# Last layer: GpSimd's turns of gathers wait for TensorE's signals in place of VectorE's

## The chip, the cores and the metric

The kernel runs on one core of a Trainium2 chip. The metric is device time in microseconds (us) of one execution, the median of several runs. The engines are TensorE (PE in the profile, with PEld for its weight loads), VectorE (DVE), ScalarE (ACT), GpSimd (POOL) and SyncE (SP). Each runs its own list of instructions in the order written; they meet through semaphores, which an instruction raises when it is done and on which another waits.

## The reference

Four graph layers on 2708 nodes with 128 features and one adjacency matrix `adj` (some eight neighbours to a row, the diagonal included), each followed by a layernorm of the sum with its input. Only the last one is touched:

```
s = x @ msg_w[:, :D].T
d = x @ msg_w[:, D:].T
messages = gelu(s[:, None, :] + d[None, :, :] + msg_b)
aggregated = einsum('ijd,ij->id', messages, adj)
new_feats = concat([x, aggregated], -1) @ upd_w.T + upd_b
h = gelu(new_feats) + x
x = layernorm(x + layernorm(h) * ln_w + ln_b)
```

Where `adj` is zero a message counts for nothing, so a row needs `d` of its neighbours alone.

## The kernel before

The rows lie in 22 blocks of 128 (the last has 20). Layers 0 to 2, and the search for each row's neighbours, take the first 415 us. By then a row has seven neighbours in slots (their row numbers in `IX`, their weights in `T8`) with its diagonal as an eighth; what is over goes to lists, four tiles of 128 entries for each pair of blocks.

The last layer works in 11 turns (`NG3`); turn g has blocks 2g and 2g+1. Its rows of `d` lie in DRAM (`near3`, in the profile `near`), and GpSimd fetches them with indirect DMAs, 128 rows in one: four into `Go` for the list tiles, then seven into `G3` for each of the two blocks, 18 a turn (11 in the last, whose block 21 has no neighbours beyond its own diagonal). All of them are issued by `gather`, so every one has line L950.

What the engines do in turn g, in the order written:

- VectorE adds the own share to the listed messages (`listed_before_gelu`, L1858, signal `v_opre`), does the same for the first block (`before_gelu`), prepares M for the lists of turn g+3 (L1750, L1751), weighs and sums the block's messages (`aggregate`, L1881 and L1884, signal `v_agg`), updates and normalizes the rows of turn g-1 (`update`, L1800 to L1814), does `before_gelu` for the second block, builds `A` for turn g+1 (`list_to_rows`, L1773, which first waits for `p_sums` of turn g, as `A` has one buffer), sums the second block, and takes the list of turn g+2 from PSUM (`take_list`, L1759 to L1767, whose last instruction casts the row numbers `IO` and signals `v_list`).
- TensorE sorts the entries of turn g+2 into lists (`lists`, tiles E and M, signal `p_list`), sums the listed messages over A (`aggregate_listed`, tiles A and msgo, signal `p_sums`), adds each block's sum to it (`aggregate`, tiles ident and agg, signal `p_agg`), puts up the own share of turn g+1, and multiplies the sums by the update's weights (`new_features`, tiles u2T_s and aggS, signal `p_nf`).
- ScalarE does the gelus of the messages (L1180, L1176), the square roots of the layernorms (L1197), the copy of the sums from PSUM (`aggregated`, L1186, after both blocks' `p_agg`) and the gelu of the new features (`features`, L1192, after `p_nf`).
- GpSimd only gathers. Its turn g starts when list g is there (`v_list`) and, as `Go` has two buffers, when turn g-2's `Go` was read (`v_opre`). `G3` has six buffers; block n's gathers wait for the sum of block n-3 (`v_agg`, `LEAD3` = 3).

Of the kernel before, what the change touches and what calls it, by code (L numbers as in the profile page):

```python
# [43 lines left out]
LEAD3 = 3  # L44
# [39 lines left out]
def build(nc, x, xT, adj, adjT, w0, w0T, a0, w1T, b1, w2, w2T, a2, wsT, wdT, msg_b, u1T, u2T, upd_b, ln_w, ln_b, out):  # L84
# [17 lines left out]
    with ctx:  # L102
# [3 lines left out]
        def sem(name):  # L106
            return ctx.enter_context(nc.semaphore(name))
# [4 lines left out]
        def rn(n):  # L112
            return P if n < NB - 1 else LAST
# [182 lines left out]
        p_agg, p_opre, p_sums, p_nf = sem("p_agg"), sem("p_opre"), sem("p_sums"), sem("p_nf")  # L296
# [11 lines left out]
        v_h, v_out, v_s, v_pre, v_agg, v_opre = sem("v_h"), sem("v_out"), sem("v_s"), sem("v_pre"), sem("v_agg"), sem("v_opre")  # L308
# [609 lines left out]
        def _(pool):  # L918
# [30 lines left out]
            def gather(dst, table, index, signal):  # L949
                pool.indirect_dma_start(out=dst, out_offset=None, in_=table,  # L950
                                        in_offset=bass.IndirectOffsetOnAxis(ap=index, axis=0)).then_inc(signal, 16)
# [51 lines left out]
            pool.wait_ge(s_n3, 16 * len(GROUPS2))  # L1003
            for g in range(NG3):
                pool.wait_ge(v_list, g + 1)
                if g >= 2:
                    pool.wait_ge(v_opre, g - 1)
                for k in range(CAP):
                    gather(Go[:, g % 2, k, :], near3[:, :], IO[:, g, k:k + 1], s_go[g % 2])
                for n in range(2 * g, min(2 * g + 2, NB - 1)):  # L1010
                    if n < LEAD3:
                        pool.wait_ge(c_d, len(GROUPS2))
                    else:
                        pool.wait_ge(v_agg, n - LEAD3 + 1)
                    for k in range(TOP):
                        gather(G3[0:rn(n), n % QUEUE3, k, :], near3[:, :], IX[0:rn(n), n, k:k + 1], s_g[n % QUEUE3])

# [930 lines left out]
```

## Time and profile before

| what | us |
| --- | --- |
| median of 3 runs | 758.64 (758.6 to 759.57) |
| the profiled execution: its own time | 757.0 |
| its span in the trace | 755.2 |
| GpSimd's first gather of the last layer | 415.29 |
| VectorE's turns 0 to 10 begin (L1858) | 444.09, 460.26, 506.01, 527.26, 561.26, 582.52, 619.82, 641.06, 678.54, 698.57, 723.81 |
| busy of the span: PE, DVE, ACT, POOL | 57%, 64%, 39%, 44% |

The page gives each engine's busy time, the idle time before each group of instructions and what ended it. A releaser called "remote" or "issue" means that the trace shows nothing that the engine would still have to wait for: what it waited for had, by the records, been done before. The timeline lists instructions by start time, with the idle time of their engine before them in brackets.

### The profile page before, as it was taken

The numbers are of one execution on the slowest core, as the hardware profiler recorded it, in microseconds if no ns is written. First come the engines' busy times: TensorE is split into PE (matmuls) and PEld (weight loads), VectorE is DVE, ScalarE is ACT, GpSimd is POOL, SyncE is SP. The second block draws the span as 40 slices with busy tenths as digits, with TensorE's granted clock in tenths as the row PEclk, the third lists the DMA queues.
The fourth block names the chain that finished last, engine by engine and source line by source line (L and its number), as shares of the span: only waits on it lengthen the run. The fifth ranks groups of instructions, "written<-read, shape, count | busy, mean of one in ns | idle before, by whom it ended". The sixth has DMA issues, their size and how long they took to land.

```text
span 755.2 us, 6625 instructions
## 1 busy us (share of the span) xinstructions
PE 428.9 (57%) x1945; PEld 260.4 (34%) x1945; DVE 483.9 (64%) x1467; ACT 298.1 (39%) x356; POOL 334.5 (44%) x492
## 2 busy tenths in 40 slices
PE   5221259999899999999427945052243133225131
PEld 4121234444446554545416734031232122212020
DVE  2654649988558599325455669179669559558564
ACT  2664763479535259955313012112212112213231
POOL 5222406655502255200370747627737727727600
PEclk9655557999999999999855977566767757757655
DMA  8999977999502249910222111202202202202200
GB/s 333 405 422 428 385 277 278 345 423 427 238 0 75 75 170 405 423 55 15 79 66 64 49 36 53 59 14 56 60 21 59 53 21 60 53 24 59 49 14 7
DMA packets 29964, 115.81 MB, mean 153 GB/s; under 512 B 8492, under 2 KB 16902, under 8 KB 21158
## 3 DMA queue, kind: packets, MB, share of 16 engines
q1 hardware_dynamic: 19970, 76.84, 26.0%
q0 software_dynamic: 9952, 38.49, 15.9%
q8 instruction: 16, 0.26, 0.1%
q14 instruction: 26, 0.21, 0.1%
HBM read 111.15 MB, written 4.16 MB: 153 GB/s over the span
## 4 chain that ended last, share of the span: by engine, by line
PE 37%; DVE 24%; DMA 12%; issue 10%; another core or an unknown queue 10%; ACT 5%; SPq 0%; DVEq 0%; ACTq 0%
PE ps L122 36%; DMA ring<-in_adjT_dram 10%; DVE agg L1884 4%; DVE G L1881 2%; DMA rows<-in_adj_dram 2%; DVE G L1869 2%; DVE A L1773 1%; DVE M L1751 1%; ACT G L1176 1%; DVE st L1787 1%; DVE t L1805 1%; DVE Mh L1750 1%; DVE t L1808 1%; DVE yo L1814 1%
## 5 line engine op out<-in xcount | busy, mean ns | idle before, releaser
L950 POOL DMA_INDIRECT G<-near,IX x147 | 139.8, 951 | 44.8 <-issue 44.8
L122 PE MATMUL ps<-ident,agg 128*128 128x128 f32 (+1 forms) x44 | 13.9, 410 | 190.3 <-DVE agg L1884 168.2
L122 PE MATMUL ps<-ring,hwu 128*128 128x512 f32 (+3 forms) x264 | 112.2, 578 | 1.0 <-ACT hwu L1043 1.0
L122 PE MATMUL ps<-ring,xT_s 128*128 128x512 f32 (+1 forms) x264 | 105.9, 545 | 0.0
L950 POOL DMA_INDIRECT Go<-near,IO x44 | 42.8, 972 | 90.8 <-DVE IO L1767 59.3
L1534 DVE FIND_INDEX8 I<-V,rows 128x8 uint32<-128x452 f32 (+1 forms) x132 | 81.5, 622 | 0.0
L1544 DVE MAX8 V<-rows 128x8 f32<-128x452 f32 (+1 forms) x132 | 79.4, 615 | 0.8
L122 PEld LDWEIGHTS ps<-ident,agg 128*128 128x128 f32 (+1 forms) x44 | 9.2, 255 | 195.6 <-DVE agg L1884 171.8
L122 PEld LDWEIGHTS ps<-ring,hwu 128*128 128x128 f32 (+1 forms) x264 | 50.2, 200 | 62.5 <-issue 61.3
L1050 ACT ACTIVATE binT<-ring 128x2708 bf16<-128x2708 f32 (+1 forms) x22 | 54.0, 2455 | 32.6 <-PE ps L122 28.6
L1035 ACT ACTIVATE binT<-ring 128x2708 bf16<-128x2708 f32 (+2 forms) x22 | 52.7, 2407 | 30.8 <-DMA ring<-in_adjT_dram 30.8
L122 PE MATMUL ps<-E,M 128*128 128x273 f32 (+2 forms) x192 | 53.9, 441 | 17.0 <-DVE IO L1767 10.5
L122 PEld LDWEIGHTS ps<-ring,xT_s 128*128 128x128 f32 x264 | 44.9, 190 | 42.2 <-issue 42.1
L966 POOL DMA_DIRECT2D rows<-in_adj_dram x18 | 10.8, 598 | 104.7 <-DVE I L1534 98.3
L122 PE MATMUL ps<-u,binT 128*128 128x4 bf16 (+1 forms) x484 | 18.1, 167 | 65.2 <-ACT binT L1035 65.2
L1126 ACT ACTIVATE binT<-ring 128x2708 bf16<-128x2708 f32 (+1 forms) x22 | 53.8, 2445 | 2.3 <-DMA ring<-in_adjT_dram 2.2
L950 POOL DMA_INDIRECT G<-near2f,WIX x22 | 21.5, 979 | 67.6 <-DMA near2f<-hwu 61.2
L122 PEld LDWEIGHTS ps<-E,M 128*128 128x128 f32 x192 | 39.8, 229 | 29.8 <-issue 22.3
L1773 DVE TENSOR_SCALAR A<-iota,erow,entry 128x256 f32<-128x256 f32 x44 | 15.3, 410 | 43.0 <-remote 42.9
L1197 ACT ACTIVATE std<-mv,eps 128x2 f32<-128x2 f32 x22 | 6.5, 296 | 87.9 <-issue 40.1
L975 POOL TENSOR_TENSOR look<-places,posf 128x336 f32<-128x336 f32 (+1 forms) x22 | 16.5, 748 | 53.3 <-DVE posf L1563 53.3
L1884 DVE TENSOR_REDUCE agg<-G 128x128 f32<-128x1024 f32 x21 | 39.5, 1879 | 0.7
(262 smaller groups left out, 827.7 us busy)
## 6 DMA issues: line engine op xcount, KB each, us to landing
ring<-in_adjT_dram SPq DMA_DIRECT2D x46, 1354.0 KB, 18.9
rows<-in_adj_dram POOLq DMA_DIRECT2D x17, 1354.0 KB, 9.3
rows<-in_adj_dram SPq DMA_DIRECT2D x4, 1354.0 KB, 26.5
G<-near,IX POOLq DMA_INDIRECT x147
xT_s<-in_xT_dram SPq DMA_DIRECT2D x1, 1354.0 KB, 6.3
out_dram<-yo SPq DMA_DIRECT2D x21, 64.0 KB
near2f<-hwu SPq DMA_DIRECT2D x5, 256.0 KB
near<-pd SPq DMA_DIRECT2D x4, 256.0 KB
```

The source lines that it names most:

```text
L122: return pe.matmul(dst, lhsT, rhs, start=start, stop=stop, skip_group_check=True)
L950: pool.indirect_dma_start(out=dst, out_offset=None, in_=table, in_offset=bass.IndirectOffsetOnAxis(ap=index, axis=0)).then_inc(signal, 16)
L975: lk.done(pool.tensor_tensor(look[0:r, :, :], places[0:r, :].unsqueeze(1).broadcast_to([r, TOP, SEGS * 8]), posf[0:r, n, :].unsqueeze(2).b ...
L1035: act.activation(binT[0:rn(j), q % 2, 0:w], ring[0:rn(j), j % RING, 0:w], ACT.Sign).then_inc(c_sg, 1)
L1050: act.activation(binT[0:rn(j), p % 2, :], ring[0:rn(j), j % RING, :], ACT.Sign).then_inc(c_sg, 1)
L1126: act.activation(binT[0:rn(j), j % 2, :], ring[0:rn(j), j % RING, :], ACT.Relu, scale=-1.0, accum_out=negs[0:rn(j), j:j + 1]).then_inc(c_n ...
L1534: return dve.max_index(I64[0:rn(n), n % 2, 8 * s:8 * s + 8], V64[0:rn(n), n % 2, 8 * s:8 * s + 8], segment(n, s))
L1544: dve.max(V64[0:rn(n), n % 2, 8 * s:8 * s + 8], segment(n, s)).then_inc(v_max, 1)
L1773: last = dve.tensor_scalar(A[:, k, :], iota[:, 0:2 * P], erow[:, g, k:k + 1], entry[:, g, k, 1:2], ALU.is_equal, ALU.mult)
L1869: dve.tensor_tensor(G3[0:r, q, 0:TOP, :], G3[0:r, q, 0:TOP, :], own.unsqueeze(1).broadcast_to([r, TOP, D]), ALU.add).then_inc(v_pre, 1)
L1881: few.done(dve.tensor_tensor(at, at, slot_weights[0:r, n, :].unsqueeze(2).broadcast_to([r, TOP + 1, D]), ALU.mult))
L1884: dve.tensor_reduce(agg[0:r, n % 2, :], at.rearrange("p k d -> p d k"), AX.X, ALU.add).then_inc(v_agg, 1)
```

## The change

Two waits of GpSimd are put on other signals; nothing else is different, and every engine's instructions stand in the order of before. At the start of a turn g, GpSimd waited (from turn 2 on) until VectorE had read the listed rows of turn g-2 (`v_opre`). Now it waits, from turn 1 on, until TensorE has summed the listed messages of turn g-1 (`p_sums`). Ahead of block n (from block 3 on) it waited until VectorE had summed block n-3 (`v_agg`); now until TensorE has added that sum to the others (`p_agg`, the next step of the same block).

```
@@ block of GpSimd, last layer
             for g in range(NG3):
                 pool.wait_ge(v_list, g + 1)
-                if g >= 2:
-                    pool.wait_ge(v_opre, g - 1)
+                if g:
+                    pool.wait_ge(p_sums, g)
                 for k in range(CAP):
                     gather(Go[:, g % 2, k, :], near3[:, :], IO[:, g, k:k + 1], s_go[g % 2])
                 for n in range(2 * g, min(2 * g + 2, NB - 1)):
                     if n < LEAD3:
                         pool.wait_ge(c_d, len(GROUPS2))
                     else:
-                        pool.wait_ge(v_agg, n - LEAD3 + 1)
+                        pool.wait_ge(p_agg, n - LEAD3 + 1)
                     for k in range(TOP):
                         gather(G3[0:rn(n), n % QUEUE3, k, :], near3[:, :], IX[0:rn(n), n, k:k + 1], s_g[n % QUEUE3])
```

## Rows read from the trace of the kernel before

**Rows 1.** Page, costliest groups: operation and count, busy, mean ns, idle before, releaser

```profile
L950 POOL DMA_INDIRECT G<-near,IX x147 | 139.8, 951 | 44.8 <-issue 44.8
```

**Rows 2.** Waits, 445 to 755 us: who waited for whom, us, times, longest

```profile
POOL Go L950 <- DVE IO L1767: 59.3, 5, 13.8
DVE A L1773 <- remote: 42.9, 4, 15.7
```

**Rows 3.** Windows, one period of two turns: stretch, length, engines' busy time, granted clock, DMA share

```profile
561.60:620.20 58.60, 19.45 (x69) 13.97 (x70) 40.59 (x85) 13.38 (x19) 34.22 (x37) 0.67 0.18 45
```

**Rows 4.** Timeline, GpSimd: start, length, operation, idle before it and releaser

```profile
415.29 0.97 POOL L950 DMA_INDIRECT Go<-near,IO  x1 [18.17 <-DMA near<-pd]
...
444.45 0.94 POOL L950 DMA_INDIRECT Go<-near,IO  x1 [6.95 <-DVE IO L1767]
...
502.99 0.94 POOL L950 DMA_INDIRECT Go<-near,IO  x1 [13.75 <-DVE IO L1767]
...
561.62 1.15 POOL L950 DMA_INDIRECT Go<-near,IO  x1 [11.63 <-DVE IO L1767]
...
584.33 0.94 POOL L950 DMA_INDIRECT Go<-near,IO  x1 [0.30 <-issue]
...
605.55 0.94 POOL L950 DMA_INDIRECT G<-near,IX  x1 [0.30 <-issue]
...
620.18 1.15 POOL L950 DMA_INDIRECT Go<-near,IO  x1 [13.69 <-DVE IO L1767]
...
678.90 1.15 POOL L950 DMA_INDIRECT Go<-near,IO  x1 [13.30 <-DVE IO L1767]
...
701.63 0.94 POOL L950 DMA_INDIRECT Go<-near,IO  x1 [0.30 <-issue]
```

**Rows 5.** Timeline, all engines, turns 4 and 5 (GpSimd's gathers left out)

```profile
561.26 0.69 DVE L1858 TENSOR_TENSOR msgo<-Go,ownL 128x512 f32<-128x512 f32 x1
...
565.69 1.89 PE L122 MATMUL ps<-A,msgo 128*128 128x256 f32 x8
...
579.43 0.80 PE L122 MATMUL ps<-ident,agg 128*128 128x128 f32 x2 [10.26 <-issue]
...
582.52 0.69 DVE L1858 TENSOR_TENSOR msgo<-Go,ownL 128x512 f32<-128x512 f32 x1
582.82 0.38 ACT L1192 ACTIVATE hh<-ps 128x256 f32<-128x256 f32 x1 [2.18 <-PE ps L122]
...
586.65 1.89 PE L122 MATMUL ps<-A,msgo 128*128 128x256 f32 x8
...
592.52 0.42 DVE L1807 TENSOR_TENSOR t<-t,lnw_b 128x256 f32<-128x256 f32 x1 [0.34 <-DVE t L1805]
...
612.25 1.38 DVE L1773 TENSOR_SCALAR A<-iota,erow,entry 128x256 f32<-128x256 f32 x4 [8.13 <-remote]
```

**Rows 6.** Timeline, VectorE: the same late starts in other turns

```profile
440.84 0.76 DVE L1759 COPY listed<-ps 128x580 f32<-128x580 f32 x1 [7.26 <-remote]
...
495.05 1.38 DVE L1773 TENSOR_SCALAR A<-iota,erow,entry 128x256 f32<-128x256 f32 x4 [15.75 <-remote]
...
553.69 1.38 DVE L1773 TENSOR_SCALAR A<-iota,erow,entry 128x256 f32<-128x256 f32 x4 [10.87 <-remote]
...
670.96 1.38 DVE L1773 TENSOR_SCALAR A<-iota,erow,entry 128x256 f32<-128x256 f32 x4 [8.13 <-remote]
```

**Rows 7.** Timeline, TensorE around turn 0, and ScalarE in turns 9 and 10

```profile
429.16 5.63 PE L122 MATMUL ps<-E,M 128*128 128x128 f32 x32
...
450.76 1.89 PE L122 MATMUL ps<-A,msgo 128*128 128x256 f32 x8
...
719.68 1.06 ACT L1176 ACTIVATE G<-G 128x1024 f32<-128x1024 f32 x1 [4.01 <-remote]
...
727.76 0.38 ACT L1192 ACTIVATE hh<-ps 128x256 f32<-128x256 f32 x1 [2.59 <-PE ps L122]
```

**Rows 8.** One line's instructions: L1773, count, ns min/median/max, first and last start

```profile
L1773 DVE TENSOR_SCALAR A<-iota,erow,entry x44: 394/406/490, 432.2 to 718.9; 128x256 f32<-128x256 f32 x44
```

More of the change, by code:

```diff
@@ L1005, in _ @@
                 pool.wait_ge(v_list, g + 1)
-                if g >= 2:
-                    pool.wait_ge(v_opre, g - 1)
+                if g:
+                    pool.wait_ge(p_sums, g)
                 for k in range(CAP):
@@ L1013, in _ @@
                     else:
-                        pool.wait_ge(v_agg, n - LEAD3 + 1)
+                        pool.wait_ge(p_agg, n - LEAD3 + 1)
                     for k in range(TOP):
```

## The prediction

> **What bounds the kernel now.** Read the waits first, then the timeline of one period. From 445 us on GpSimd waits five times, 59.3 us in all, for the list of row numbers that VectorE makes, and VectorE waits four times, 42.9 us in all, ahead of A, for something "remote" [rows 2]. In the window of a period no engine is full: of 58.6 us VectorE works 40.6, GpSimd 34.2, TensorE 19.5, and the DMA engines are busy 18% of the time [rows 3]. So neither work nor bytes set the end; a loop of waits does.
>
> The timeline shows the loop. GpSimd issues a turn of 18 gathers at 951 ns each and 0.30 between them [rows 1, 4], goes straight on with the next turn (584.33, idle 0.30), and then stands still for some 13 us until VectorE has the next list [rows 4]. VectorE reaches A of the turn at about 604.1 (612.25 less its idle 8.13) and starts it only at 612.25. What A waits for is `p_sums`, and those matmuls had ended at 588.54 (586.65 and 1.89) [rows 5]. The signal thus came 23.7 us after its work. That is what "remote" means here.
>
> What holds it? Compare the late starts with the start of GpSimd's run of gathers. 612.25 is 50.6 us after 561.62; 553.69 is 50.7 after 502.99; 495.05 is 50.6 after 444.45; 670.96 is 50.8 after 620.18: each time a run of 36 gathers [rows 4 to 6]. In the first turn of the layer 440.84 is 25.55 after 415.29, a run of 18. So all five come at 1.406 to 1.42 us per gather issued, while the gathers are issued each 1.25. My reading, a mechanism inferred and not seen: each gather leaves about 0.16 us of work behind, and while that backlog lasts signals of TensorE and, less, of VectorE are held; it is cleared some 0.16 us per gather after the last one. Not all are held, and not from the start: `p_nf` of turn 4 led to hh at 582.82 with no delay, 21.2 us into the run; what is first late stands at 588.5 (TensorE) and at 592.52 (VectorE, 0.34 us) [rows 5], 27 and 31 us into it.
>
> **The change part by part.** Nothing is removed from an engine, and no instruction moves. GpSimd's wait is put later: from VectorE's reading of the listed rows to the end of TensorE's sums.
>
> The block waits: the sum of a block ends on TensorE within 0.3 to 2 us of VectorE's; the matmul itself is 0.80 [rows 5]. Behind a waiting GpSimd stand only gathers of blocks that VectorE needs a turn later, so by itself I cost this at nothing, with 2 us a turn as the bound if the cover were gone.
>
> The turn waits: `p_sums` comes 6.3 us after VectorE begins a turn (561.26 to 565.69 and 1.89) or 6.0 (582.52 to 588.54) [rows 5]. Turn 1 of the gathers has no such wait before; it started at 444.45, and can now only start after 450.76 and 1.89, plus 0.25 for the hand-over: 452.9 [rows 4, 7]. That is 8.4 us later. Every later run starts after the sums of the turn before it instead of at the list. Against this stands a gain: GpSimd no longer runs ahead of signals that are held by its own gathers. If `p_sums` is held, GpSimd stops, and the backlog clears after 18 gathers and not after 36.
>
> Is `p_sums` held in the new order? It is worked out 21.0 us into the run (588.54 less 567.58), where before it was 26.9 (588.54 less 561.62). 21.2 is the latest age at which a signal of TensorE was still on time, so I take it as on time, barely. Then GpSimd still issues 36 in a row (its 18 last until 22.5), and what is held is what follows. The period is then 36 x 1.406 = 50.6 and, instead of the 7.9 from A to the next run (612.25 to 620.18), the 6.3 from the next turn's start to its sums, as A was already made: 56.9 for 58.56, a gain of 1.6 in each.
>
> The sum. First run: 452.9 and 50.6 is 503.5. In it VectorE doesn't wait 15.75 us for A as before [rows 6], so it should have the next turn's sums ready to be released; next start 503.5 (if not, 509.8). Three periods of 56.9 bring the last run to 674.2 (680.5), before 678.90 [rows 4]. It has 29 gathers, 40.8 us: released at 715.0, where before the last late signal came at 719.68 [rows 7], 40.78 after 678.90. From there I have two ends. If VectorE is then where it was, all is 4.7 earlier: 752.3 in terms of the profiled 757.0. If only the features of turn 9 wait, hh starts at 715.1 in place of 727.76 [rows 7], 12.7 earlier: 744.3. VectorE has had 6.3 us more of the turn done when the run starts, which is nearer to the second, and I take that: 744.3; the median of the runs lies 1.6 above the profiled run, so 746. With the later first start both ends move to 750.6 and 758.6.
>
> **The rivals.**
>
> GpSimd is stopped in each turn. If `p_sums` is held at 21 us, or `p_agg` of the first block is, a run has 18 gathers and clears 25.3 us after its start. Nine such turns, 25.3 to 26.4 each, put turn 10 at 680.6 to 690.5, before 701.63 [rows 4]; its 11 gathers clear in 15.5 us, and from the last late signal to the end there are 35.5 (719.68 to 755.2), or 27.4 from hh (727.76). With the 1.8 around the span that is 725 to 743. For it: 21.0 lies on the edge, and in turn 0 the matmuls of a list ended 19.5 us into the run (429.16 and 5.63, less 415.29), and VectorE got them only at 440.84 [rows 4, 6, 7]. Against: 582.82.
>
> No change. The held signal clears with the run of 36 whichever it is, and the 6.3 that the start is put later are those that VectorE is ahead: 752 to 758, mostly the case of the worse end above.
>
> Slower: a signal is held early. The sums of the second block of a turn leave TensorE 12.7 us into the new run (580.23, of 579.43 and 0.80 [rows 5], less 567.58), where before they were 18.6 into the old. If they are held until the 18 gathers clear at 25.3, the copy of the sums, the features, E and M and the sums of the next list still follow, 8.3 us from that block's matmul to 588.54 [rows 5]. A turn is then 33.6 where it is 29.3 on average now, so turn 10 starts at 755.3 and not at 701.63 [rows 4], 53.7 later; 2.6 come back as its run clears after 15.5 and not 18.1, and 8.1 if only hh waits at the end: some 800. If it strikes in two or three turns alone, 4.3 each beside the 8.4 and with the same return of 10.7 at most, 760 to 770. It decides where signals are held from 12 us on; for it speaks that turn 0 held a signal of 19.5 us, so that no age is safe for certain; against it that 582.82 shows 21.2 us without a delay [rows 5].
>
> A lock between the two engines. VectorE's A takes 394 to 490 ns, median 406, in all 44 places [rows 8], beside gathers or not, and at 612.25 it resumes 5.8 us after the last gather ended (605.55 and 0.94) [rows 4, 5]; so the row shows a wait for a signal, not an operation blocked by one gather. Were the wait the gathers' own, whatever they wait for, the run of 36 would stay, and would start 6.3 later in each of four periods: 757.0 and 25 is 782. The Trainium skill, "SBUF — State Buffer", section "SBUF: two separate sides", has such a rule: GpSimd and VectorE share one port pair, an exclusive lock that is held for a whole instruction, and the loser blocks fully. The trace disagrees so far, by the 5.8 us and the unchanged 406 ns.
>
> **How the numbers follow.** Runs of 36 stay, 744 to 752 and a little over: 0.43, the forecast, 746. GpSimd stopped in each turn, 725 to 743: 0.31. Within 0.2%, which is about what a measurement of this kernel can tell from no change (757.1 to 760.2): 0.08. Held early, 760 to 800: 0.13. The lock, 782: 0.05. Faster is 0.43 and 0.31, 0.74; slower 0.18. The range 725 to 760 takes in the first three, 0.82.
>
> **What would show it.** The first gather of turn 1 at 452.9, and the run after it at 503 to 510. Whether GpSimd goes from turn to turn with 0.30 idle every second time (forecast) or waits in each turn (first rival). Whether A is still preceded by "remote" waits of 8 us or more: by the forecast no, they move to hh, the std or the sums of a block. Late signals should clear at 1.41 us per gather of the run, whatever its length; if they clear at a time that doesn't scale with the gathers issued, the reading of the backlog is wrong. An early hold would show as a copy of the sums or an hh that starts 10 us or more after its matmuls, with GpSimd standing still.

## The result, and the profile after

The changed kernel takes 737.83 us, median of 10 runs, against 759.1 before; the ratio of the two is 0.971 (0.968 to 0.974), 2.9% faster. The ratios, here and below, go by the runs within 1.5% of the fastest of their kernel, which leaves out one of these ten (764.23 us). Its profiled execution has a span of 736.0 for 755.2. The layers ahead ended 3.3 us later in it (447.43 for 444.09 at VectorE's turn 0), so the last layer itself is 22.5 us shorter.

The waits from 445 to 736 us (who waited for whom, us in all, times, longest) answer to [rows 2]:

```profile
DVE G L1869 <- DMA G<-near,IX: 33.7, 7, 6.6
POOL Go L950 <- PE ps L122: 31.2, 3, 15.2
POOL Go L950 <- remote: 18.5, 5, 3.8
DVE agg L1884 <- remote: 5.7, 2, 3.3
```

VectorE's 42.9 us ahead of A are gone. It now waits for the data of the gathers, which before it never did for long, and the "remote" waits have moved to GpSimd. GpSimd's timeline answers to [rows 4] (start, length, operation, idle before it):

```profile
456.06 1.03 POOL L950 DMA_INDIRECT Go<-near,IO  x1 [15.19 <-PE ps L122]
...
478.81 1.15 POOL L950 DMA_INDIRECT Go<-near,IO  x1 [0.31 <-issue]
...
513.54 0.94 POOL L950 DMA_INDIRECT Go<-near,IO  x1 [12.12 <-PE ps L122]
...
539.70 0.94 POOL L950 DMA_INDIRECT Go<-near,IO  x1 [3.92 <-PE ps L122]
...
565.86 0.94 POOL L950 DMA_INDIRECT Go<-near,IO  x1 [3.67 <-remote]
...
591.88 0.94 POOL L950 DMA_INDIRECT Go<-near,IO  x1 [3.63 <-remote]
...
692.62 0.94 POOL L950 DMA_INDIRECT Go<-near,IO  x1 [0.30 <-issue]
```

Turn 1 starts at the sums of turn 0, 8.6 us after VectorE's turn 0 begins (0.4 before). Turns 1 and 2 are still one run of 36 gathers; the next starts 57.5 us after the first. Turns 4 to 9 (539.70 to 670.04) each start after a stop of 3.6 to 3.9 us, 26.0 to 26.2 us after the one before. Turn 10 follows turn 9 without one (692.62, idle 0.30). A turn that stands alone, over all engines, for [rows 5]:

```profile
601.64 0.38 ACT L1192 ACTIVATE hh<-ps 128x256 f32<-128x256 f32 x1 [2.18 <-issue]
...
604.41 0.94 POOL L950 DMA_INDIRECT G<-near,IX  x1 [0.30 <-issue]
...
605.53 1.89 PE L122 MATMUL ps<-A,msgo 128*128 128x256 f32 x8
...
606.95 1.09 DVE L1869 TENSOR_TENSOR G<-G,ps 128x896 f32<-128x896 f32 x1 [4.71 <-DMA G<-near,IX]
...
613.31 0.94 POOL L950 DMA_INDIRECT G<-near,IX  x1 [0.30 <-issue]
...
617.99 0.94 POOL L950 DMA_INDIRECT Go<-near,IO  x1 [3.73 <-remote]
```

GpSimd's next turn waits for the sums that TensorE finished at 607.42. It ends its last gather at 614.25 and stands until 617.99: the signal took 10.6 us. That is 26.1 us after the run's start at 591.88. The data of the gathers doesn't come late like this: VectorE's wait at 606.95 ends 2.5 us after the gather that it waits for was issued (604.41), the eleventh of the run. In the kernel before, the DMA packets of all 36 gathers of the run from 561.62 begin 1.65 to 1.86 us after their issue, the last ones no later than the first, while the signal of TensorE in that run came 23.7 us late. Two turns in the windows (as [rows 3]) take 52.1 us, with the same work of VectorE and GpSimd as before:

```profile
565.86:617.99 52.13, 20.79 (x68) 14.85 (x68) 40.65 (x85) 13.39 (x19) 34.40 (x37) 0.66 0.20 50
```

Where the 22.5 us come from: turn 1 starts 8.3 us later, measured from VectorE's turn 0; turn 10 starts 12.4 us earlier (692.62 less 447.43, for 701.63 less 444.09); from there to the end it is 43.4 and not 53.6, 10.2 less.

### The profile page after: what moved, and what is told of

Read it like the earlier page. It is cut to its first block, busy times and chain, and to the rows that moved or that the text cites. A ratio compares the mean times of both kernels' runs of the same rounds, so it can differ in the third digit from the quotient of the medians.

```text
span 736.0 us, 6626 instructions
## 1 busy us (share of the span) xinstructions
PE 443.8 (60%) x1945; PEld 267.0 (36%) x1945; DVE 483.9 (66%) x1467; ACT 298.2 (41%) x356; POOL 333.7 (45%) x492
## 4 chain that ended last, share of the span: by engine, by line
PE 41%; issue 15%; DMA 14%; DVE 13%; POOL 6%; ACT 5%; another core or an unknown queue 4%; SPq 1%; POOLq 0%; DVEq 0%; ACTq 0%
PE ps L122 39%; DMA ring<-in_adjT_dram 14%; POOL G L950 4%; DVE agg L1884 2%; POOL Go L950 2%; DVE G L1881 1%; DVE G L1869 1%; ACT G L1176 1%; DVE M L1751 1%; ACT binT L1035 1%; PE ps L1288 1%; PE ps L1294 1%; DVE Mh L1750 1%; DVE A L1773 1%
## 5 line engine op out<-in xcount | busy, mean ns | idle before, releaser
L122 PE MATMUL ps<-ring,hwu 128*128 128x512 f32 (+3 forms) x264 | 115.0, 589 | 1.0 <-ACT hwu L1043 1.0
L122 PE MATMUL ps<-ident,agg 128*128 128x128 f32 (+1 forms) x44 | 16.2, 467 | 145.1 <-DVE agg L1884 87.1
L122 PE MATMUL ps<-E,M 128*128 128x273 f32 (+2 forms) x192 | 62.3, 490 | 25.0 <-DVE IO L1767 10.5
L122 PEld LDWEIGHTS ps<-ident,agg 128*128 128x128 f32 (+1 forms) x44 | 10.6, 295 | 151.8 <-DVE agg L1884 90.6
L122 PEld LDWEIGHTS ps<-E,M 128*128 128x128 f32 x192 | 44.2, 254 | 41.7 <-issue 33.0
L1176 ACT ACTIVATE G<-G 128x1024 f32<-128x1024 f32 (+1 forms) x22 | 22.5, 1023 | 55.4 <-issue 38.3
L1869 DVE TENSOR_TENSOR G<-G,ps 128x896 f32<-128x896 f32 x21 | 22.7, 1081 | 33.7 <-DMA G<-near,IX 33.7
L122 PEld LDWEIGHTS ps<-u,binT 128*128 128x128 bf16 (+1 forms) x484 | 16.0, 104 | 69.2 <-ACT binT L1035 66.1
## 6 DMA issues: line engine op xcount, KB each, us to landing
rows<-in_adj_dram SPq DMA_DIRECT2D x4, 1354.0 KB, 26.4
```

Source lines behind the costliest of these rows:

```text
L122: return pe.matmul(dst, lhsT, rhs, start=start, stop=stop, skip_group_check=True)
L1176: act.activation(at, at, ACT.Gelu).then_inc(c_msg, 1)
L1869: dve.tensor_tensor(G3[0:r, q, 0:TOP, :], G3[0:r, q, 0:TOP, :], own.unsqueeze(1).broadcast_to([r, TOP, D]), ALU.add).then_inc(v_pre, 1)
```

## The experiments

Each was timed against the kernel before on the same chip, and only ratios are compared across them. All start from the kernel before or from the changed one, as said.

**The turn's wait alone.** The changed kernel with the blocks' wait of before:

```
-                        pool.wait_ge(p_agg, n - LEAD3 + 1)
+                        pool.wait_ge(v_agg, n - LEAD3 + 1)
```

> Only the wait at a turn's start is changed (TensorE's sums of lists); blocks wait for VectorE as before. Theory 1 (the signal of the sums is held by GpSimd's own gathers, so GpSimd stops after 18 gathers and the rest clears): the time of the change, 735 to 740, and turns of 26.0 to 26.2 us. Theory 2 (the gain needs both waits): 742 to 757.

Measured: 743.27 us, ratio 0.971 (0.962 to 0.980), the same as the change. GpSimd stops at the same places; the waits from 440 us on:

```profile
POOL Go L950 <- PE ps L122: 28.6, 2, 15.0
POOL Go L950 <- remote: 22.9, 6, 4.1
```

In the change, the blocks' wait thus adds nothing that these intervals show.

**The blocks' wait alone.** The changed kernel with the turn's wait of before:

```
-                if g:
-                    pool.wait_ge(p_sums, g)
+                if g >= 2:
+                    pool.wait_ge(v_opre, g - 1)
```

> Only the blocks' wait is changed (TensorE's sum of block n-3); a turn starts as before. Theory 1 (held signals stop GpSimd wherever it waits for one): the sum of a turn's first block is awaited ahead of the last 7 of 36 gathers, so runs are cut to 29 if that signal is held: 740 to 752; if it comes on time, as before: 757 to 760. Theory 2 (GpSimd's later start is what counts): 757 to 760.

Measured: 725.89 us, ratio 0.949 (0.941 to 0.956), a larger gain than that of the change, and a time below what either theory gave. GpSimd's timeline:

```profile
447.61 0.94 POOL L950 DMA_INDIRECT Go<-near,IO  x1 [6.79 <-DVE IO L1767]
...
488.94 0.96 POOL L950 DMA_INDIRECT G<-near,IX  x1 [5.04 <-remote]
...
593.17 0.95 POOL L950 DMA_INDIRECT G<-near,IX  x1 [3.09 <-remote]
...
619.00 0.95 POOL L950 DMA_INDIRECT G<-near,IX  x1 [3.28 <-remote]
```

The first run begins at the list and is cut after 29 gathers, 41.3 us later; the last ones are cut after 18, 25.8 to 25.9 us apart. VectorE's waits ahead of A are shorter here, but not gone:

```profile
DVE A L1773 <- remote: 22.4, 5, 5.7
```

So the blocks' wait does all that the turn's wait does, once that is gone, without the late first start.

**A signal of ScalarE.** The changed kernel, with the turn's wait on ScalarE's gelu of the same messages:

```
-                    pool.wait_ge(p_sums, g)
+                    pool.wait_ge(c_msgo, g)
```

> A turn waits for ScalarE's gelu of the listed messages, which ends some 2 to 4 us ahead of TensorE's sums of them; all else as in the change. Theory 1 (signals of TensorE are held, ScalarE's are not): GpSimd passes without a stop, runs of 36 gathers come back, 745 to 760. Theory 2 (GpSimd itself can't pass a wait for a late signal before its gathers are worked off, whoever gives it): stops of 3 to 4 us in each turn stay, 735 to 741.

Measured: 735.2 us, ratio 0.962 (0.955 to 0.970). That is the number which theory 2 expected, but not for its reason. In the timeline GpSimd passes the turn's start after 18 gathers and stops where it waits for TensorE's sum of a block, 29 gathers and 41.4 us into the run:

```profile
444.49 0.98 POOL L950 DMA_INDIRECT Go<-near,IO  x1 [8.52 <-ACT msgo L1180]
...
467.70 1.14 POOL L950 DMA_INDIRECT Go<-near,IO  x1 [0.30 <-issue]
...
485.89 0.95 POOL L950 DMA_INDIRECT G<-near,IX  x1 [4.48 <-remote]
```

It stops there three times. At turns 3, 6 and 9 it stands 4.4 to 4.5 us for ScalarE, but as the gelu is only then done: it goes on 0.8 us after the gelu's end each time. So a wait does not stop GpSimd by itself; a fresh signal of TensorE does. The first theory holds for ScalarE's signal; that its time was off because the blocks' wait was left in is my reading, and the three stops there fit it.

**An older signal of TensorE.** The changed kernel, with the turn's wait on the sums of one turn earlier:

```
-                if g:
-                    pool.wait_ge(p_sums, g)
+                if g >= 2:
+                    pool.wait_ge(p_sums, g - 1)
```

> A turn waits for TensorE's sums of the turn before the last, a signal some 20 us older; blocks as in the change. Theory 1 (what stops GpSimd is that the signal of this run is held): the older one has come, no stop, runs of 36, 750 to 760. Theory 2 (a wait for TensorE's semaphore stops GpSimd, whatever its age): 735 to 741.

Measured: 726.25 us, ratio 0.948 (0.940 to 0.956), as with the blocks' wait alone; I had again not reckoned with the blocks' wait. The waits show GpSimd stopped by a late signal ahead of a block seven times, and at no turn's start:

```profile
POOL G L950 <- remote: 25.9, 7, 5.2
```

**The first start free.** The changed kernel, turn 1 without the new wait:

```
-                if g:
+                if g >= 2:
                     pool.wait_ge(p_sums, g)
```

> As the change, but turn 1 of the gathers starts as before, without waiting for the sums of turn 0 (some 8 us earlier). Theory 1 (the first start is a loss, what follows repeats at 26 us a turn): 728 to 735, a ratio of 0.960 to 0.968 to before. Theory 2 (the first start is hidden, VectorE is behind anyway): as the change, ratio 0.971.

Measured: 726.98 us, ratio 0.952 (0.946 to 0.958). The late first start costs some 1.9% of the time, more than its 8.3 us, as the first run is now cut too (the stop of turn 2 wasn't there in the change):

```profile
449.11 0.94 POOL L950 DMA_INDIRECT Go<-near,IO  x1 [6.74 <-DVE IO L1767]
...
475.48 0.94 POOL L950 DMA_INDIRECT Go<-near,IO  x1 [4.10 <-PE ps L122]
```

**A pause and nothing else.** The kernel before, its waits untouched, with eight writes of GpSimd after a turn's gathers. The expectation speaks of a pause after each block; in fact it stands once in each turn, so that theory 1 should have read 18 x 1.25 and 3.5, some 26 us a turn.

```
+                for k in range(8):
+                    rest.done(pool.memset(look[:, :, :], 0.0))
```

> The kernel before, and nothing but a pause in GpSimd after each block's seven gathers or after each turn (here after each block): eight small writes of its own, each waited for, 3 to 4 us. Theory 1 (signals are held by a backlog that grows by 0.16 us a gather and clears in any pause, whatever GpSimd waits for): waits of 8 us and more ahead of A vanish; 18 gathers and two pauses are 28 to 31 us a turn, 745 to 775. Theory 2 (what helps is waiting for the signal itself): the late starts stay, and the pauses come on top, 790 to 830.

Measured: 724.99 us, ratio 0.950 (0.944 to 0.956). Turns are 26.4 us apart (556.86 to 583.23), and after turn 0 no wait of VectorE for something "remote" is left.

```profile
552.94 3.55 POOL L1020 MEMSET look<- 128x336 f32 x8
556.86 0.95 POOL L950 DMA_INDIRECT Go<-near,IO  x1 [0.37 <-POOL look L1020]
...
583.23 0.95 POOL L950 DMA_INDIRECT Go<-near,IO  x1 [0.37 <-POOL look L1020]
```

No signal was exchanged for another here. What helps is that GpSimd issues no gathers for 3.5 us.

**Shorter pauses.** The same with five writes (2.2 us), and with two (0.9 us).

```
-                for k in range(8):
+                for k in range(5):
```

> As the kernel with a pause after each turn, with five writes in place of eight: 2.2 us and not 3.5. 18 gathers then take some 24.9 us and would need 25.3. Theory 1 with room for a few us of backlog: 0.4 to 0.6 us stay over in each turn, late starts at most in the last turns, 710 to 722. Theory 2 (a pause shorter than what is needed clears nothing): late starts in every second turn again, 745 to 765.

> As the kernel with a pause after each turn, with two writes in place of eight: 0.9 us. 18 gathers take some 23.6 us and would need 25.3; 1.7 us stay over in each turn. Theory 1: the room (some 3 us, since signals are first late 21 to 27 us into a run) is used up after two or three turns, then late starts of 4 to 15 us come back: 725 to 760. Theory 2 (any pause resets the state): no late start, turns of 23.6 us, 695 to 712.

Measured: 0.958 (0.948 to 0.968) with five, 0.988 (0.980 to 0.997) with two, each by two runs of four. Five writes can't be told from the eight (0.944 to 0.956); with two most of the gain is gone. That fits a backlog that needs 25.3 us per turn, where five writes give 24.7 (18 x 1.25 and 2.2) and two give 23.4, but it is no measure of it. Whether five have room to spare, as I had written, stays open.

**Gathers further apart.** The kernel before, with a write after every gather; first one of a single column that isn't waited for:

```
+                        pool.memset(flat(look, at, 1, 1), 0.0)
```

> The kernel before, with one tiny write of GpSimd after each gather, some 0.1 to 0.4 us, so that gathers are issued about as fast as the backlog clears (1.41 us). Theory 1: with a pitch of 1.4 us or more no signal is late, and a turn takes 18 times the pitch, 25.3 to 29 us: 720 to 745; with a pitch below 1.4 the late starts stay but still clear at the same 1.41 us a gather. Theory 2 (lateness comes from the number of gathers issued without a wait, not from their pace): runs of 36 keep their late starts and lengthen, 760 to 800.

Measured: ratio 1.001 (0.997 to 1.005). The write went into the gap between two gathers, whose pitch stayed at 1.25 us:

```profile
425.57 0.11 POOL L1008 MEMSET look<- 128x1 f32 x1
425.88 0.94 POOL L950 DMA_INDIRECT Go<-near,IO  x1 [0.19 <-issue]
426.81 0.12 POOL L1008 MEMSET look<- 128x1 f32 x1
427.12 0.94 POOL L950 DMA_INDIRECT Go<-near,IO  x1 [0.19 <-issue]
```

It says nothing of the pace, only that work of GpSimd beside its gathers doesn't help. So once more, with a write that is waited for, of 336 columns and then of 132:

```
+                        rest.done(pool.memset(look[:, :, :], 0.0))
```

> The kernel before with a write of some 0.4 us that GpSimd waits for after every gather, so that gathers are issued some 1.5 us apart and never in a closer row. Theory 1 (each gather needs 1.41 us to be worked off, and what is issued faster piles up): nothing piles up, no late start ahead of A, turns of 18 times the pitch, 26 to 29 us, 722 to 750. Theory 2 (lateness comes with the number of gathers since the last stop): waits of 8 us and more ahead of A after 36 gathers stay, 757 to 800.

Measured: 758.53 us, ratio 0.993 (0.989 to 0.997), with gathers 1.61 us apart, slower turns than I had reckoned (30.1 us from 536.84 to 566.91) and hardly a gain in all. But VectorE waits 71.3 us for gathers in this layer, and never for something "remote".

```profile
536.84 0.95 POOL L950 DMA_INDIRECT Go<-near,IO  x1 [0.27 <-POOL look L1020]
...
566.91 0.95 POOL L950 DMA_INDIRECT Go<-near,IO  x1 [0.27 <-POOL look L1020]
```

> As the kernel with a write after every gather, with a write of 132 columns in place of 336, which should put gathers some 1.42 to 1.46 us apart and not 1.61. Theory 1 (a gather is worked off in 1.41 us): at 1.42 or more still no late start ahead of A, a turn takes 25.6 to 26.3 us and the ratio to before is 0.94 to 0.955 (718 to 728). If a gather needs more than 1.41 us when nothing else rests, late starts come back in the later turns: 730 to 755.

Measured: 728.78 us, ratio 0.959 (0.953 to 0.964), a little above the 0.955 expected. GpSimd's timeline, and below it the waits of VectorE for gathers, the largest of its list:

```profile
549.97 0.95 POOL L950 DMA_INDIRECT Go<-near,IO  x1 [0.27 <-POOL look L1020]
550.92 0.22 POOL L1012 MEMSET look<- 128x132 f32 x1
551.41 0.95 POOL L950 DMA_INDIRECT Go<-near,IO  x1 [0.27 <-issue]
...
577.28 0.95 POOL L950 DMA_INDIRECT Go<-near,IO  x1 [0.27 <-POOL look L1020]
```

```profile
DVE G L1873 <- DMA G<-near,IX: 49.3, 10, 6.5
```

The pitch of most gathers is 1.44 us; some take longer, so that the turn is 27.3 and the mean pitch of the layer 1.5. From 440 us on no wait for something "remote" is left, on any engine. Runs are here as long as the layer, with no stop. So it is the pace that makes signals late, not the number of gathers since a stop; 1.5 us on the mean is slow enough, and 1.25 is not. That 1.41 would do is not shown.

**Half the rows.** The kernel before with gathers of 64 rows:

```
-                    gather(Go[:, g % 2, k, :], near3[:, :], IO[:, g, k:k + 1], s_go[g % 2])
+                    gather(Go[0:64, g % 2, k, :], near3[:, :], IO[0:64, g, k:k + 1], s_go[g % 2])
...
+                        gather(G3[0:64, n % QUEUE3, k, :], near3[:, :], IX[0:64, n, k:k + 1], s_g[n % QUEUE3])
```

> The kernel before with gathers of 64 rows in place of 128 (the other half of the rows in the last layer keeps old or zero neighbours, so that part of the output is left out; two writes of zeros, some 10 us, stand ahead of the first gather). If the backlog is work per row: a gather clears in clearly less than 1.41 us, late starts shrink or vanish, 700 to 745. If it is work per instruction: late starts come at 1.41 us per gather again, 757 to 775.

Measured: 771.53 us, ratio 1.013 (1.005 to 1.020), the writes ahead included. GpSimd's run starts at 456.80, and the first A of VectorE that waits (here L1777, as lines have been added) is as late as before:

```profile
456.80 0.90 POOL L950 DMA_INDIRECT Go<-near,IO  x1 [7.30 <-DVE IO L1771]
```

```profile
507.46 1.38 DVE L1777 TENSOR_SCALAR A<-iota,erow,entry 128x256 f32<-128x256 f32 x4 [14.42 <-remote]
```

50.66 us for 36 gathers, 1.407 each, where 128 rows take 1.406. What piles up is paid per gather, not per row.

## Why the prediction was right or wrong

**The reading of what bounds the kernel held.** Late signals, cleared at some 1.41 us per gather of the run, was an inference; the paced and the paused kernels show its core: slower gathers or a pause remove the late starts with no wait changed, and half the rows leave 1.407. That the gathers leave work behind is still an inference: their data is not behind. The runs cut at 18 and 29 gathers give the same law with GpSimd's own start behind it: 25.8 to 26.2 and 41.3 to 41.4 us, for 25.3 and 40.8.

**The forecast case was wrong, its range right.** The forecast said faster, by 1.7%, through runs of 36 that go on; the gain of 2.9% came another way. The step that failed: "21.2 is the latest age at which a signal of TensorE was still on time, so I take it as on time, barely." For GpSimd's turns 5 to 9 the sums were done 15.5 to 23 us into the run and came at 26.0 to 26.2 all the same, the sums of 607.42 after 10.6 us. So it was in the main the rival "GpSimd is stopped in each turn" that came, priced at 725 to 743; 737.83 lies in it. Two of its terms stand: turns of 25.3 to 26.4 (26.0 to 26.2 measured), and a tail from turn 10's start of 42.9 or 51.0 (43.4). Two do not: GpSimd was not stopped at turns 2 and 10, so that turns 1 and 2 took 57.5 us in place of 50.6 to 52.8, and turn 9 took 22.6. These two partly cancel, and the range covers the result because it took in this rival; for the forecast's own path, that is luck. A single on-time signal of a kernel with other stops was no ground for a threshold, and turn 0, where a signal of 19.5 us was held, spoke for the rival. I had it in the list and gave it less weight. I also took 27 us as the age of the first late signal of TensorE, where turn 1 of the kernel before has one of 24.9, the sums done at 469.33 for the run from 444.45:

```profile
467.44 1.89 PE L122 MATMUL ps<-A,msgo 128*128 128x256 f32 x8
```

What the forecast case says of two turns, 56.9 us, was 52.1.

**The first start** was sized rightly: 8.4 predicted, 8.3 measured. The run behind it took the worse of my two ends, 57.5 us and not 50.6: turns 1 and 2 did go as one run, and VectorE's turn 2 began only at 509.37, after late signals in that run. That this start costs 1.9% was seen only when it was taken back.

**The blocks' wait "by itself I cost this at nothing"** holds within the change (0.971 with or without it) and is wrong by itself: alone it gives 0.949. I had looked at what it holds up, not at whether its signal is one that GpSimd's gathers delay. It is, and it stops the run as well.

**The rivals that fell.** No signal was held so early that turns grew to 33 us; hh still came at once 9.8 us into a run (601.64, in the period above). The lock between VectorE and GpSimd did not decide: the late starts went when only the pace of the gathers was changed, and when the pace was left as it was and a pause was put in.

## What to carry to other kernels

Read a "remote" wait as a question of when the signal came, and divide its distance from the start of GpSimd's run by the number of gathers: if the quotient is the same everywhere, the gathers hold the signals, and a faster issue should buy nothing (no run here issues faster). Let GpSimd then rest, at a place where its data isn't urgent, or let it wait for a recent signal of the engine that is held, but not for its very first turn. A kernel that waits for TensorE at the blocks alone (0.949), one that pauses (0.950) and one that frees the first start (0.952) beat the change, with intervals that overlap among themselves; each turn then takes about what 18 gathers need, so I expect the next gain from fewer gathers; no run tries it.

## What the runs showed of the hardware

GpSimd is busy with a gather for 0.94 us and issues one every 1.25, but late signals come 1.41 us per gather after the start of a long run, with 128 rows or 64. At that pace signals of TensorE come up to 25.7 us late in the kernel before (469.33, for A at 495.05 [rows 6]), and those of VectorE up to 3.8 (what a gelu reads done at 604.12, the gelu begun at 607.92). ScalarE's were never seen late: where VectorE or TensorE wait for one, they go on within 0.1 us of the end of its work. Nor was the gathers' own data. What the backlog consists of was not settled. Nor was why an age of 15.8 us was on time in the first run after a rest of 15.2 us (471.83, for 478.81), and one of 13.5 after a rest of 3.8 (683.50, for 692.62), where 15.5 was late after a rest of 3.6; nor whether rests shorter than needed add up over turns. No run isolates it.

Writes of GpSimd are another matter. In the kernel with a write of 336 columns after every gather, pieces of A beside these writes of some 0.4 us took up to twice their time:

```profile
L1777 DVE TENSOR_SCALAR A<-iota,erow,entry x44: 394/410/801, 433.1 to 719.3; 128x256 f32<-128x256 f32 x44
...
688.38 1.90 DVE L1777 TENSOR_SCALAR A<-iota,erow,entry 128x256 f32<-128x256 f32 x4
...
689.07 0.43 POOL L1012 MEMSET look<- 128x336 f32 x1
```

Of the 44 pieces 21 are longer than 490 ns, each beside such a write; beside gathers the longest is 490 [rows 8], and 542 in the changed kernel. So VectorE's pieces are longer beside the writes, by 0.4 us at most. The Trainium skill, "SBUF — State Buffer", section "SBUF: two separate sides", has a rule of such a lock: of GpSimd's operation and one of VectorE in a two-port mode, the one that starts first has the shared ports for its whole length and the other blocks. The records do not bear it out here: the piece of 801 ns, the first of those at 688.38, began 0.7 us ahead of the write and ended 0.3 us before the write did. Whether A runs in such a mode no row tells, so that what lengthens the pieces stays open.
